# Four fused stages on one core: semaphores and first tiles of a stage handled inside the stage ahead, and a new order of steps in the cross-attention

## The edit

Each stage becomes a generator. It first declares its semaphores and its early tiles and hands out a `Stage` with `start_counts` (clear and preset) and `load` (its first DMAs); then it gets the following stage's object and builds its block. The clearing for stage n+1 sits in GpSimd's list of stage n, in its first trip; the early loads sit in the SyncE list of stage n, in its last trip. L0's own semaphores are cleared in the block that loads the constants, and the constants shrink from 2310 to 262 columns. L1's late weights move from ScalarE's queue to SyncE's, and its waits for them move to the steps that use them. In cross, the layer norm on VectorE is split in two steps, and the lists of TensorE, VectorE, ScalarE and GpSimd are reordered.

```diff
-def start_counts(nc, sems):
-    with nc.Block() as block:
-        @block.gpsimd
-        def _(pool):
-            for s, _ in sems:
-                nc.gpsimd.sem_clear(s)
+class Stage:
+    def start_counts(self, nc):
+        for s, _ in self.sems:
+            nc.gpsimd.sem_clear(s)
+        for s, per in self.sems:
+            if per:
+                nc.gpsimd.sem_inc(s, per)
...
 # in L0, L1 and cross
+            def load_following(i):
+                if last_trip(i):
+                    sp.wait_ge(next_cleared, 1)
+                    sp.wait_ge(stored, 16 * 2)
+                    following.load(sp)
+            def clear_following(i):
+                if first_trip(i):
+                    following.start_counts(nc)
+                    nc.gpsimd.sem_inc(next_cleared, 1)
...
 # L1: early loads
+        def load(sp):
+            sp.dma_start(x_in[:], xv[0]).then_inc(x_loaded, 16)
+            for dst, src in ((edge[:], ...), (maa_w1[:], ...), (maa_w2a[:], ...), (maa_w2b[:], ...),
+                             (td_w1[:], ...), (td_w2[:], ...), (state0[:], ...)):
...
 # L1, GpSimd and TensorE
-            pool.wait_ge(weights_in, 16 * 7)
+            def front_edge(i):
+                pool.wait_ge(weights_in, 16 * 7)
-            pe.wait_ge(heads_in, 16 * 40)
...
 # cross: early loads
+        def load(sp):
+            sp.dma_start(raw[0][:].rearrange("p (c n) -> p c n", c=DC),
+                         weight(dram[f"{L}wk1"])[:, :, 0:WIDTH]).then_inc(raw_in[K], 16)
+            sp.dma_start(ctxT[:], cv[0]).then_inc(ctx_loaded, 16)
+            sp.dma_start(x_in[:], x_first[0]).then_inc(x_loaded, 16)
...
 # cross, GpSimd
-            staggered_halves(pool, [(1, normalise(0)), (1, normalise(1)), (2, rstd),
-                                    (2, ctx_for_v), (1, residual), (3, ctx_for_k)])
+            staggered_halves(pool, [(2, rstd), (1, normalise(0)), (1, normalise(1)),
+                                    (2, ctx_for_v), (1, residual), (3, ctx_for_k),
+                                    (None, clear_following)])
 # cross, ScalarE
-            staggered_halves(act_e, [(1, exps(0)), (1, exps(1)), before_half(2)(extra_keys),
-                                     (2, keys), (1, turned), (1, attended_hi), (2, queries),
+            staggered_halves(act_e, [(1, exps(0)), (1, exps(1)), (1, turned),
+                                     before_half(2)(extra_keys), (2, keys), (1, attended_hi),
+                                     (2, queries),
 # cross, VectorE (norm_in: statistics; norm_out: the normalised tile)
-            staggered_halves(dve, [(1, softmax_in(0)), (1, softmax_in(1)), (1, softmax_sum(0)),
-                                   (1, values(0)), (1, softmax_sum(1)), (1, values(1)), (2, norm),
+            staggered_halves(dve, [(2, norm_in), (1, softmax_in(0)), (1, softmax_in(1)),
+                                   (1, softmax_sum(0)), (2, norm_out), (1, values(0)),
+                                   (1, softmax_sum(1)), (1, values(1)),
                                    (0, output), (1, turned), (2, weighted),
 # cross, TensorE
+                pe.wait_ge(s_sub, NP * i)          # in turn_norm
-                                  (2, keys), (1, turn(0)), (1, turn(1)),
-                                  before_half(1)(constant_row), (2, turn_norm), (1, attend),
-                                  (2, queries)])
+                                  (1, turn(0)), (2, turn_norm), (1, turn(1)), (2, keys),
+                                  before_half(1)(constant_row), (1, attend), (2, queries)])
...
 # L3: early load
+        def load(sp):
+            sp.dma_start(x_in[:], xv[0]).then_inc(x_loaded, 16)
...
 # program start
-                sp.dma_start(consts[:], dram["consts"]).then_inc(pr.consts_in, 16)
+                sp.dma_start(consts[:, 0:2 * P], dram["consts"][:, 0:2 * P]).then_inc(
+                    pr.consts_in, 16)
+                sp.dma_start(consts[:, 2 * P:2 * P + 6], dram["consts"][:, 18 * P:18 * P + 6]
+                             ).then_inc(pr.consts_in, 16)
```

More of the change, by code:

```diff
@@ L201, in tokens, with __init__ @@
     return ap.rearrange("(g t p) e -> g p t e", t=NP, p=P)
-def start_counts(nc, sems):
-    with nc.Block() as block:
-        @block.gpsimd
-        def _(pool):
-            for s, _ in sems:
-                nc.gpsimd.sem_clear(s)
-            for s, per in sems:
-                if per:
-                    nc.gpsimd.sem_inc(s, per)
+class Stage:
+    def __init__(self, sems, load=None):
+        self.sems = sems
+        self.load = load
+    def start_counts(self, nc):
[4 more added lines that the diff above has]
+                nc.gpsimd.sem_inc(s, per)
 def stage_l0(pr, x_src, x_dst):
@@ L294, in _, with load_mask @@
         def _(sp):
[L295 to L298, removed]
+            def load_mask(i):
+                if first_trip(i):
+                    for b2 in range(2):
+                        src = dram["key_mask"].rearrange("(n t) k -> t n k", t=2)[b2]
+                        sp.dma_start(key_mask[64 * b2:64 * b2 + 64, :, :],
+                                     src.partition_broadcast(64)).then_inc(mask_in, 16)
             def load_x(i):
@@ L505, in _ @@
                 (1, softmax_in(0)), (1, softmax_in(1)), (2, front_norm), (1, softmax_sum(0)),
[L506 removed]
+                (1, softmax_sum(1)), (2, front_weighted), (2, mask_in_place), (1, values(1)), (0, mlp_out),
                 (1, hidden)])
@@ L655, in sem @@
             return s
[L657 to L661, removed]
+        weights_in, late_weights_in = sem("weights_in", 0), sem("late_weights_in", 0)
+        zeroed, heads_in = sem("zeroed", 0), sem("heads_in", 0)
+        setup, pool_setup, act_setup = sem("setup", 0), sem("pool_setup", 0), sem("act_setup", 0)
+        x_loaded, res_loaded, stored = (sem(n, 16) for n in ("x_loaded", "res_loaded", "stored"))
@@ new lines, in stage_l1 @@
+        ln_s, ln2_s = pr.ln_sems(sem), pr.ln_sems(sem, "2")
+        ln_s.shift, ln2_s.shift = sem("ln_shift", 1), sem("ln2_shift", 1)
+        ln_s.minus, ln2_s.minus = sem("ln_minus", 1), sem("ln2_minus", 1)
+        xnT_ps, xa_ready, edge_ready, sx_ready, xx_ready = (sem(n, per) for n, per in (
+            ("xnT_ps", 1), ("xa_ready", 2), ("edge_ready", 1), ("sx_ready", 1), ("xx_ready", 2)))
+        w1_ps, th_ready, w2_ps, tf_ready, xm_ready = (sem(n, per) for n, per in (
+            ("w1_ps", 1), ("th_ready", 2), ("w2_ps", F), ("tf_ready", 2 * F), ("xm_ready", F)))
@@ new lines, in stage_l1 @@
+        td1_ps, td1_ready, td2_ps, ew_ready, w_ready = (sem(n, 1) for n in (
+            "td1_ps", "td1_ready", "td2_ps", "ew_ready", "w_ready"))
+        k_ps, k_ready, r_ps, r_ready, v_ps, v_ready, g_ps, tg_ready, sg_ready = (sem(n, 1) for n in (
+            "k_ps", "k_ready", "r_ps", "r_ready", "v_ps", "v_ready", "g_ps", "tg_ready",
+            "sg_ready"))
+        ruk_ready, ruk_ps, bonus_ready = sem("ruk_ready", 2), sem("ruk_ps", 1), sem("bonus_ready", 1)
+        st0_ready, vrep_ps = sem("st0_ready", 1), sem("vrep_ps", HS // 2)
@@ new lines, in stage_l1 @@
+        a_ready, scan_done, m_ready = (sem(n, HS) for n in ("a_ready", "scan_done", "m_ready"))
+        gat0_ps, gat1_ps, og_ready, cen_ps, sq_ready, var_ps, sd_ready, rstd_ready, cn_ready = (
+            sem(n, 1) for n in ("gat0_ps", "gat1_ps", "og_ready", "cen_ps", "sq_ready", "var_ps",
+                                "sd_ready", "rstd_ready", "cn_ready"))
+        gn_ready, y_ready, wo_ps, x1_ready = (sem(n, per) for n, per in (
+            ("gn_ready", 2), ("y_ready", 1), ("wo_ps", 1), ("x1_ready", 1)))
@@ new lines, in stage_l1 @@
+        xcT_ps, xc_ready, edge2_ready, sx2_ready, xk2_ready, xr2_ready = (sem(n, per) for n, per in (
+            ("xcT_ps", 1), ("xc_ready", 2), ("edge2_ready", 1), ("sx2_ready", 1),
+            ("xk2_ready", 2), ("xr2_ready", 2)))
+        fk_ps, rk_ready, kk_ready, fr_ps, tr_ready, fv_ps, mo_ready, out_ready = (
+            sem(n, 1) for n in ("fk_ps", "rk_ready", "kk_ready", "fr_ps", "tr_ready", "fv_ps",
+                                "mo_ready", "out_ready"))
+        next_cleared = sem("next_cleared", 0)
@@ new lines, in stage_l1, with early @@
+        gn_in = sem("gn_in", 0)
+        xv, ov = tokens(x_src), tokens(x_dst)
+        def early(name, shape):
+            return pr.ctx.enter_context(nc.sbuf_tensor("l1_" + name, shape, F32))
+        x_in = early("x_in", [P, NP, D])
+        maa_w1 = early("maa_w1", [P, DC, F * DM])
+        maa_w2a = early("maa_w2a", [P, D])
+        maa_w2b = early("maa_w2b", [DM, D])
+        td_w1 = early("td_w1", [P, DC, DD])
+        td_w2 = early("td_w2", [DD, D])
+        edge = early("edge", [P, DC, 2, B])
@@ new lines, in stage_l1 @@
+        state0 = early("state0", [P, DC, HS, B])
+        def load(sp):
+            sp.dma_start(x_in[:], xv[0]).then_inc(x_loaded, 16)
+            for dst, src in (
```

(156 more changed lines are left out.)

268 lines of the change are left out of this document (90 added, 178 removed).

## The program it belongs to

```python
# L0: cross-attention with 16 heads of 16, key mask, then an MLP (gelu)
x = x + attn(ln(x) @ q, ctx @ k, ctx @ v) @ cproj;  x = x + gelu(ln(x) @ fc) @ proj
# L1: a recurrent block; state s per head of 8 x 8, one scan over the 64 steps
xm = xa + sx * (maa_stack + tanh((xa + sx * maa_x) @ maa_w1) @ maa_w2)
s  = k_t * v_t + w_t * s ;  out = r_t @ (u * k_t * v_t + s)
x1 = x + group_norm(out) * silu(xg @ Wg.T) @ Wo.T ;  x = x1 + sigmoid(..) * (relu(..)**2 @ Wfv.T)
# L2: two cross-attentions with 16 heads of 128 and one added bias key and value ("cross")
for n in (1, 2):
    h = ln_n(x);  q = h @ wq + bq;  k = ctx @ wk + bk;  v = ctx @ wv + bv      # 2048 columns each
    x = x + softmax(q @ [k, bias_k].T / sqrt(128)) @ [v, bias_v] @ wo + bo
# then (placed in the last stage of the kernel) x = x + gelu(ln(x) @ w_fc1) @ w_fc2
# L3: grouped-query cross-attention, 32 heads of 8, and a last layer norm
x = ln(attn(x @ Wq, ctx @ Wk, ctx @ Wv) @ Wo + x) * gamma + beta
```

## Where the time went without the edit

| what | value |
|---|---|
| median of 3 runs | 4014.0 us |
| profiled execution, its own time | 4017.61 us |
| its span | 4015.8 us, 79227 instructions |
| busy over the span | TensorE 3535.5 us (88%), VectorE 2480.5 (62%), ScalarE 1458.3 (36%), GpSimd 1257.5 (31%) |
| 1460 to 3330 us, inside cross: TensorE busy | 1793.26 of 1870 us, granted clock 0.99 to 1.00 |
| 562 to 600 us, start of L1: TensorE busy, granted clock | 6.81 of 38 us, 0.50 |
| 3380 to 3420 us, cross to L3: the same | 21.56 of 40 us, 0.74 |

### Its profile

How to read it: one execution, slowest core, us unless ns; L and a number is a source line. 1 busy time by engine, 2 the same in 40 slices (tenths; PEclk the granted TensorE clock), 3 DMA queues, 4 the chain that set the end, 5 groups by cost and what they waited for, 6 DMA issues and landing times. The chain is left out here.

```text
span 4015.8 us, 79227 instructions
## 1 busy us (share of the span) xinstructions
PE 3535.5 (88%) x30112; PEld 3069.5 (76%) x30112; DVE 2480.5 (62%) x4217; ACT 1458.3 (36%) x2693; POOL 1257.5 (31%) x1155
## 2 busy tenths in 40 slices
PE   5888848888886699999999999999999997899996
PEld 4777735555554699998999989999899996777775
DVE  4766716777774455556555555555555553788886
ACT  2333313333332333334333343333433332344442
POOL 1222215656653222222222222222222221243333
PEclk9999978999997899999999999999999998999998
DMA  2111010000000200011111121101201111111110
GB/s 88 31 37 37 29 44 16 16 24 16 21 16 11 85 32 31 31 60 58 41 31 31 52 64 38 35 31 52 64 32 31 42 34 54 37 36 35 38 44 17
DMA packets 174117, 152.80 MB, mean 38 GB/s; under 512 B 51568, under 2 KB 169040, under 8 KB 173776
## 3 DMA queue, kind: packets, MB, share of 16 engines
q1 hardware_dynamic: 164688, 142.32, 11.7%
q10 hardware_dynamic: 9344, 9.31, 0.7%
HBM read 122.24 MB, written 29.36 MB: 38 GB/s over the span
## 5 line engine op out<-in xcount | busy, mean ns | idle before, releaser
L1643 ACT ACTIVATE x_kT<-psum,cols 128x256 f32<-128x256 f32 x512 | 215.1, 471 | 715.4 <-PE psum L1813 715.4
L1600 POOL TENSOR_TENSOR x_pn<-x_sc,x_rs 128x512 f32<-128x512 f32 x128 | 133.9, 1046 | 1003.2 <-DVE x_rs L1760 1003.2
L1779 DVE COPY x_pT<-psum 64x256 f32<-64x256 f32 x256 | 108.1, 422 | 323.5 <-PE psum L1890 317.6
L1904 PE MATMUL psum<-x_pT,x_v 128*128 128x128 f32 x2048 | 244.8, 278 | 71.2 <-DVE x_pT L1779 63.9
L1904 PEld LDWEIGHTS psum<-x_pT,x_v 128*128 128x128 f32 x2048 | 233.5, 192 | 85.0 <-issue 85.0
L1651 ACT ACTIVATE x_qT<-psum,x_bq_scaled 128x256 f32<-128x256 f32 x512 | 215.0, 471 | 164.9 <-PE psum L1813 164.9
L1745 DVE TENSOR_REDUCE x_mx<-psum 128x8 f32<-128x520 f32 x128 | 88.7, 693 | 295.0 <-PE psum L1869 295.0
L159 PE MATMUL psum<-l_wproj,l_act 128*128 128x256 f32 x1024 | 229.6, 382 | 29.7 <-ACT l_act L2116 14.9
L159 PEld LDWEIGHTS psum<-l_wproj,l_act 128*128 128x128 f32 x1024 | 191.9, 190 | 67.4 <-ACT l_act L2116 21.3
L842 POOL TENSOR_TENSOR l_m<-l_rT,l_st 128x512 f32<-128x512 f32 x128 | 192.2, 1518 | 134.8 <-issue 85.8
L1813 PE MATMUL psum<-x_ctx_k_lo,x_wk_hi 128*128 128x256 f32 x1024 | 205.9, 283 | 27.8 <-POOL x_ctx_k_lo L1574 27.8
(11 more groups left out here) (268 smaller groups left out, 8964.3 us busy)
## 6 DMA issues: line engine op xcount, KB each, us to landing
x_ctxT<-in_ctxT SPq DMA_DIRECT2D x64, 256.0 KB, 2.8
scratch<-l_outt SPq DMA_DIRECT2D x32, 256.0 KB, 2.2
l_x_in<-scratch SPq DMA_DIRECT2D x32, 256.0 KB, 2.8
l_x_res<-scratch SPq DMA_DIRECT2D x32, 256.0 KB, 3.0
x_x_in<-scratch SPq DMA_DIRECT2D x32, 256.0 KB, 3.0
cross_part<-x_outt SPq DMA_DIRECT2D x32, 256.0 KB, 3.9
x_x_res<-cross_part SPq DMA_DIRECT2D x32, 256.0 KB, 3.8
x_x_in<-cross_mid SPq DMA_DIRECT2D x32, 256.0 KB, 3.1
```

The source lines that it names most:

```text
L1600: nc.gpsimd.tensor_tensor(pn[t][:], sc[t][:, :, 0:S], rs[:, t, :].unsqueeze(2).to_broadcast([P, H, S]), ALU.mult).then_inc(p_ready, 1)
L1643: nc.scalar.activation(kT[:, h, :, 0:S], bank(PS, 4 + h // 2, [2, NB, S])[:, h % 2, :, :], ACT.Identity, bias=heads("bk", hs)[:, h:h + 1]) ...
L1904: mm = nc.tensor.matmul(bank(PS, (5, 6, 7, 0)[n], [4, P])[:, h % 4, :], v[:, t, h * HD:(h + 1) * HD], pT[t][:, h, :], start=True, stop=True)
```

## Timing with the edit

Faster: a run takes 3.3% less time than it did.

The median fell from 4013.23 us to 3882.24 us (four runs each; ratio 0.9673, 95% interval 0.9656 to 0.9690). The profiled execution of after took 3879.32 us and spans 3877.4 us, against 4015.8 us before, so the two traces have 138.4 us between them.

What follows compares the result with a forecast made beforehand. The prediction took TensorE inside cross, busy for 96%, and the handovers where it stands still as the bounds; savings of 70 + 30 + 14 + 7 + 7 - 6 = 122 us gave 4014 - 122 = 3892 us, range 3855 to 3950.

Steps and rivals of the forecast that it cites:

- the new order in cross: Cross: keys' matmuls between transposes and attend step return 1.1 of 1.2 us in each of 64 trips, 70 us.
- the start: Kernel start: fewer constants and no second block save 7 us.
- the early layer norm: Cross, VectorE: it delays the eviction of the values by some 2 us, taken to be still ahead of its use.
- The handover into L1: L0 to L1: clearing gone, tile loaded, issues on SyncE; first matmul some 12 us after last store, about 30 us saved.
- Into cross: L1 to cross: clearing and 1 MB load go, split of the first weights stays; 14 us saved.
- into L3: Cross to L3: clearing and one load go, MLP weights still loaded behind the barrier; 7 us saved.
- Clearing and late weights in the stages: Stages' first trips: clearing in GpSimd's list and possible waits for late weights lose 6 us.
- The way to the slower side: Cross: moved layer norm or early transpose wait costs TensorE 3.2 us in 64 trips; about 4090 us, slower at 0.04.

## Afterwards

### Why the prediction was right

The forecast was 3892 us (3855 to 3950), and 3882 us was measured. The largest step, the new order in cross, stood as it was reasoned. Of the smaller ones, the start came near for another reason than the one named, and the early layer norm was wrongly taken as free.

- **The order in cross: 70 us forecast, 73 measured.** The step was that TensorE's attend step (probabilities times values) waits 1.2 us a trip for VectorE's copies of the transposed probabilities, and that the keys' matmuls placed between them would take that wait away. It is the main cause of the outcome, with the handovers behind it. The wait totals of before have 59.8 us for it in 50 recorded times, those of after have none, and with this order put alone into the kernel before the time fell from 4012.3 to 3933.9 us. The composition was different: a steady trip gained 1.43 us and not 1.1, over 56 trips 79.9 us (1.2 of it is the wait; the other 0.2 is less busy time of the same matmuls, which no run explained). And 7.0 us went back in the seven trips at the start of cross and at the borders of its halves, of which 5.1 in the first: there the transposes, now ahead of the keys, waited 1.82 and 2.21 us for GpSimd's normalised probabilities.
- **The early layer norm was taken as neutral.** It is not: with the norm back in one step, and all else as changed, the kernel took 3903.4 us instead of 3882.2. Steady trips kept their 29.9 to 30.0 us; the trips at the start and end of the halves waited for the normalised tile. The forecast reasoned from the steady trip only, and did not see this support of the new order.
- **The handover into L1: 30 us forecast, 34.9 measured in the trace.** The forecast put the first matmul 12 us behind the store; it came 8.4 us behind its issue. Its two causes were right. The clearing of the semaphores in a block of its own was 12.4 us. ScalarE's queue full of issues was the rest: with the late weights and the group norm's 32 small loads put back there alone, the gap grew by 18.3 us, from 9.11 to 27.42, and the kernel to 3895.3 us. The small weights were issued on the same queue before, from 561.34 to 565.56 us, and these 4.2 us fit what is left; no run tried that by itself.
- **Into cross 14 forecast and 12.0 measured to the first scores; into L3 7 and 9.5.** The saving is 7.6 and 7.7 us of clearing with its blocks, and the rest mostly loads: with all early loads put back to the start of their stages the kernel took 3893.2 us, 11 more.
- **The start: 7 us forecast, 13.4 measured at the first matmul, and the cause named was its smaller part.** The forecast put it down to fewer constants and no second block. By these L0's first DMA came 1.5 us sooner. The other 11.8 us fit the key mask: before, VectorE waited until 24.09 us for the mask to land and converted it ahead of the first layer norm; in the changed kernel the tile of x is loaded first, and its statistics began at 12.08 us instead of 25.43, ahead of the mask. No run tried this by itself.
- **L0 itself became 11.0 us longer, so of the 13.4 only 2.4 were left.** Three things in the trace hold nearly all of that. TensorE then waited 4.30 us for the context tile and ran its first matmuls for keys in 3.75 us instead of 2.17; these two (5.9 us) were only read and not tried by a run. And GpSimd's clearing of 10.20 us held up the first residual, 5.0 us on TensorE's path: the first MLP norm's transposes came 20.8 us behind the second trip's first transposes where it was 15.8. The start less the first two is 7.5 us; that this is near the 7 of the forecast is luck.
- **Clearing and late weights in the stages: 6 us forecast, some 8 read from the traces.** L0's clearing cost 5.0 us, and 0.6 once it was moved into an idle stretch of GpSimd. In L1 the clearing for cross held GpSimd for 5.88 us, and the third trip took 46.4 us instead of 43.2 (2.1 of the 3.2 are idle time of TensorE); no run moved that one. The late weights cost nothing that shows: in L1's first two trips TensorE waited as before.
- **L1 came out 7 us shorter, which was not forecast, though its third trip was 3.2 us longer.** Its steady trips are unchanged at 41.0 us, but for a few at a lower clock. The same matmuls were busy for 581.9 us instead of 590.3, at a granted clock of 0.92 instead of 0.91. By eight traces in which L1 took 704.5 to 721.9 us this is mostly scatter of the granted clock (below).

The way to the slower side, a new TensorE wait of 3.2 us in each trip of cross, did not come: from 1460 to 3200 us matmuls waited 14.3 us in all.

### What to carry to other kernels

When the busiest engine waits the same microsecond in every trip for a copy of its own result, put an independent block of its work between the result and its use, and check the first and last trips by themselves: there the block or its inputs are missing, and steps that look free in the steady state (here the early layer norm, 17 us in such trips) decide. At a border between stages, look at what every queue does before its first useful instruction: clearing semaphores (10.2 and 5.9 us on GpSimd, none of it in the busy time) and issuing many small DMAs (0.47 us each) both hold the engine that carries them. Both can go into another engine's or the earlier stage's idle time, and idle it has to be: in a full stretch the clearing cost 5.0 and some 3 us. Look also at what the first useful step waits for without needing it, as the first layer norm here stood behind a mask.

### What the runs showed of the hardware that was not expected

L1's steady trips run the same instructions in all eight traces, and still L1 took 704.5 us in one and 721.9 in another. The windows from its first matmul to its last, with TensorE's busy time and, after the busy times, its granted clock, are of the kernel before with the new order of cross alone, and of the changed kernel with the clearing moved:

```profile
590.13:1294.64 704.51, 581.06 (x3040) 389.96 (x3040) 515.13 (x810) 249.59 (x449) 392.69 (x395) 0.92 0.05 17
```

```profile
548.63:1270.57 721.94, 595.25 (x3040) 401.53 (x3040) 509.17 (x810) 249.08 (x449) 400.25 (x399) 0.90 0.06 20
```

The same 3040 matmuls were busy for 581 or 595 us, and the length less that busy time is 123.4 and 126.7 us; over the eight traces it lies between 123 and 127 us. So 14 of the 17 us between these two follow the clock that TensorE was granted. Two of its trips, from TensorE's timeline of the second of these kernels, show where:

```profile
793.25 3.78 PE L160 MATMUL psum<-l_wo_j,l_yT 128*128 128x256 f32 x8 [2.58 <-POOL l_yT L922]
796.96 2.07 PE L1281 MATMUL psum<-l_th,l_maa_w2b 32*128 32x256 f32 x4
798.96 3.78 PE L151 MATMUL psum<-l_xm,l_wg_j 128*128 128x256 f32 x8
802.54 1.99 PE L151 MATMUL psum<-l_xm,l_wk 128*128 128x256 f32 x8
...
881.60 3.48 PE L160 MATMUL psum<-l_wo_j,l_yT 128*128 128x256 f32 x8 [2.57 <-POOL l_yT L922]
885.01 1.13 PE L1281 MATMUL psum<-l_th,l_maa_w2b 32*128 32x256 f32 x4
886.07 1.99 PE L151 MATMUL psum<-l_xm,l_wg_j 128*128 128x256 f32 x8
```

Both times TensorE had stood idle for 2.6 us, and eight matmuls of this shape take 3.78 us at the lower level of the clock (granted 0.50 from 793.25 us) and 1.99 at the upper (1.00 from 885.01 us). In the second case the upper level comes back within the first product, in the first case only after three groups, and the trip took 44.5 us instead of 40.8. Why some trips fall to the one and some to the other, the rows do not tell. The Trainium skill, "TensorE: Matmul & The Clock Gate", section "Part 1: The HAM clock gate", says that the clock has just two levels, half and full; the granted 0.50 and 1.00 and the two durations agree.

Of the 138.4 us between the two traces, the 7.0 in L1 are of this kind: 8.3 us less busy time of the same matmuls, and 1.4 us more of idle time. So a difference of under some 15 us between two single traces of this kernel is to be read stage by stage before it is given to a cause.
